# A graph network's edge loop on one Trainium2 core: the second layer's bias written into PSUM by ScalarE instead of by a TensorE product

### What does this kernel compute?

```python
radial = _gaussian_smearing(distances)                          # 50 Gaussians per edge
edge_features = jnp.concatenate([x[row], x[col], radial], axis=-1)
h = silu(edge_features @ Wm1 + bm1)
h = silu(h @ Wm2 + bm2)
messages = h @ Wm3 + bm3
out = jax.ops.segment_sum(messages, col, num_segments=x.shape[0])
u = silu(jnp.concatenate([x, out], axis=-1) @ Wu1 + bu1)
u = u @ Wu2 + bu2
u = silu(u @ Wi1 + bi1)
return u @ Wi2 + bi2
...
x = _layernorm(x + _L0_gnn_ref(x, edge_index, edge_attr_16, edge_weight, ...), axis=-1)
```

### What was edited?

A bias tile `b2_all`, the bias repeated on all 128 partitions, is loaded by one more DMA. From half group 2 on, ScalarE copies it into the second layer's bank (128 partitions x 512) in step h, behind the Gaussians' Exp, once `h2` of h-2 has been made; TensorE leaves its bias product out and waits for that fill instead of for `h2`. The first two half groups keep the product. The loads counted by `weights_loaded` become 17.

```diff
+        b2_all = sb("b2_all", [P, D])
...
+            sp.dma_start(b2_all[:, :], row_of(bm2).broadcast_to([P, D])).then_inc(weights_loaded, 16)
...
-                pe.wait_ge(weights_loaded, 16 * 16)
+                pe.wait_ge(weights_loaded, 17 * 16)
...
-            def second_tiles(k, tiles):
-                nc.tensor.matmul(l2_ps[k][:, 0:tiles * D], ones_bf[0:3, :],
-                                 b2_rhs[:, 0:tiles, :].rearrange("p t d -> p (t d)"), start=True, stop=True)
+            def second_tiles(k, tiles, filled=False):
+                if not filled:
+                    nc.tensor.matmul(l2_ps[k][:, 0:tiles * D], ones_bf[0:3, :],
+                                     b2_rhs[:, 0:tiles, :].rearrange("p t d -> p (t d)"), start=True, stop=True)
                 for j in range(tiles):
                     mm = nc.tensor.matmul(l2_ps[k][:, j * D:(j + 1) * D], h1[:, k, j * TILE:(j + 1) * TILE],
                                           w2half[:, :], start=False, stop=True, skip_group_check=True)
...
                 if later(h, 2):
-                    pe.wait_ge(h2_ready, h - 1)
-                second_tiles(k % 2, half_edges(h) // TILE).then_inc(l2_done, 1)
+                    pe.wait_ge(b2_filled, h - 1)
+                second_tiles(k % 2, half_edges(h) // TILE, later(h, 2)).then_inc(l2_done, 1)
...
                 if loops(h) or h + 2 < H:
                     gaussians(h + 2, (k + 2) % SLOTS)
+                if later(h, 2) and (loops(h) or h < H):
+                    act.wait_ge(h2_ready, h - 1)
+                    nc.scalar.activation(l2_ps[k % 2][:, :].rearrange("p (t d) -> p t d", d=D),
+                                         b2_all[:, :].rearrange("p (a d) -> p a d", a=1).broadcast_to([P, HT, D]),
+                                         ACT.Copy).then_inc(b2_filled, 1)
```

More of the change, by code:

```diff
@@ L253, in gnn_kernel @@
         l2_done = sem("l2_done")
+        b2_filled = sem("b2_filled")
         tanh2_done = sem("tanh2_done")
@@ L979, in _ @@
                 copy_turned(h)
-            act.wait_ge(weights_loaded, 16 * 16)
+            act.wait_ge(weights_loaded, 17 * 16)
             for c in range(NCH):
@@ L1117, in _ @@
                                       bank[6 + q][:, 0:4 * G].rearrange("p (j g) -> p g j", g=G)).then_inc(tables_done, 1)
-            dve.wait_ge(weights_loaded, 16 * 16)
+            dve.wait_ge(weights_loaded, 17 * 16)
             nc.vector.tensor_scalar(w2half[:, :], w2[:, :], 0.5, None, ALU.mult)
```

### Where does the old version spend its time?

The page is one execution under the profiler, slowest core; times in us unless marked ns, Lnnn a source line. Parts: engine busy times, 40 slices in busy tenths (PEclk is TensorE's granted clock), DMA queues, the critical chain, the costliest instruction groups (busy, mean ns, idle before and its releaser), DMA issues.

```text
span 1043.2 us, 21638 instructions
## 1 busy us (share of the span) xinstructions
PE 928.9 (89%) x6111; PEld 703.4 (67%) x6111; DVE 631.9 (61%) x1332; ACT 524.5 (50%) x875; POOL 764.7 (73%) x803
## 2 busy tenths in 40 slices
PE   6599999999989989989988998999998788888885
PEld 5358777776767766766766776776876566565554
DVE  5665686667556557557557556465566555565555
ACT  2365565545535545545545445444545555465554
POOL 6477777777777777777777777777777777777772
PEclk8799999999989999999999999998999999899996
DMA  9744443334434434434434434344334334343322
GB/s 193 189 125 100 110 126 104 107 109 113 112 89 111 108 96 111 112 92 113 112 90 113 112 89 110 93 109 110 94 108 110 105 97 107 92 110 99 100 71 63
DMA packets 68152, 112.52 MB, mean 108 GB/s; under 512 B 20545, under 2 KB 43602, under 8 KB 68134
## 3 DMA queue, kind: packets, MB, share of 16 engines
q1 hardware_dynamic: 37894, 58.95, 20.3%
q0 software_dynamic: 25184, 51.63, 19.8%
q10 hardware_dynamic: 5056, 1.73, 0.8%
HBM read 106.44 MB, written 5.79 MB: 108 GB/s over the span
## 4 chain that ended last, share of the span: by engine, by line
POOL 56%; issue 20%; PE 14%; DMA 5%; DVE 2%; ACT 1%; POOLq 1%; SPq 0%; DVEq 0%; ACTq 0%
POOL rows L536 56%; PE bank L702 3%; PE bank L709 3%; DMA rows<-p_rows,index 2%; PE bank L723 2%; PE bank L688 2%; PE bank L697 2%; DMA base_row<-base_i 1%; PE bank L706 1%; DMA dst_i<-in_dst_dram 1%; PE bank L647 1%; DMA near<-rel_rows 1%; ACT th L941 0%; POOLq L533 0%; PE bank L680 0%
## 5 line engine op out<-in xcount | busy, mean ns | idle before, releaser
L536 POOL DMA_INDIRECT rows<-p_rows,index x771 | 741.9, 962 | 247.4 <-issue 223.5
L941 ACT ACTIVATE th<-bank 128x512 f32<-128x512 f32 x202 | 120.4, 596 | 411.5 <-PE bank L702 411.3
L1241 DVE SCALAR_TENSOR_TENSOR h<-th,bank 128x512 f32<-128x512 f32 x202 | 138.6, 686 | 293.3 <-ACT th L941 290.1
L709 PE MATMUL bank<-w2half,h 128*128 128x128 f32 x1612 | 238.3, 292 | 0.0
L709 PEld LDWEIGHTS bank<-w2half,h 128*128 128x128 f32 x1612 | 199.5, 195 | 47.1 <-issue 46.9
L723 PE MATMUL bank<-hot,h 128*128 128x64 f32 x1612 | 210.3, 274 | 0.0
L702 PE MATMUL bank<-feat,left 128*128 128x512 f32 x404 | 210.0, 602 | 0.0
L723 PEld LDWEIGHTS bank<-hot,h 128*128 128x128 f32 x1612 | 199.1, 194 | 0.0
L697 PE MATMUL bank<-ident,rows 128*128 128x128 f32 x771 | 123.1, 282 | 79.0 <-DMA rows<-p_rows,index 78.5
L1256 DVE SCALAR_TENSOR_TENSOR h<-th,bank 128x512 f32<-128x512 f32 x202 | 137.8, 682 | 66.2 <-ACT th L951 54.5
L894 ACT ACTIVATE feat<-near,offset 128x512 f32<-128x512 f32 x202 | 143.9, 713 | 10.3 <-DMA near<-rel_rows 10.3
(11 more groups left out here) (147 smaller groups left out, 435.3 us busy)
## 6 DMA issues: line engine op xcount, KB each, us to landing
near<-rel_rows SPq DMA_DIRECT2D x101, 256.0 KB
near<-in_edge_weight_dram SPq DMA_DIRECT2D x100, 200.0 KB
rows<-p_rows,index POOLq DMA_INDIRECT x771
left<-q_rows SPq DMA_DIRECT2D x101, 32.0 KB
p_rows<-p_out SPq DMA_DIRECT2D x6, 256.0 KB
q_rows<-q_out SPq DMA_DIRECT2D x6, 256.0 KB, 3.9
src_b<-src_rows ACTq DMA_DIRECT2D x20, 64.0 KB
out_dram<-p_out SPq DMA_DIRECT2D x5, 256.0 KB, 2.5
```

Source lines behind the costliest of these rows:

```text
L536: nc.gpsimd.indirect_dma_start(rows[:, s, j, :], None, table, bass.IndirectOffsetOnAxis(ap=index[:, s, j:j + 1], axis=0)).then_inc(gathere ...
L709: mm = nc.tensor.matmul(l2_ps[k][:, j * D:(j + 1) * D], h1[:, k, j * TILE:(j + 1) * TILE], w2half[:, :], start=False, stop=True, skip_grou ...
L941: nc.scalar.activation(th1[:, k % 2, 0:size], pre_ps[k % 2][:, 0:size], ACT.Tanh, scale=0.5)\
L1241: nc.vector.scalar_tensor_tensor(out=h1[:, k % 2, 0:size], in0=th1[:, k % 2, 0:size], scalar=1.0, in1=pre_ps[k % 2][:, 0:size], op0=ALU.ad ...
```

### How fast was the old version?

| | |
|---|---|
| median of 3 runs | 1044.08 us (1041.57 to 1047.41) |
| the profiled execution's own time, its span | 1045.21 us, 1043.2 us |
| TensorE products, busy | 928.9 us, 89% |
| TensorE weight loads, busy | 703.4 us, 67% |
| GpSimd, busy | 764.7 us, 73% |
| VectorE, busy | 631.9 us, 61% |
| ScalarE, busy | 524.5 us, 50% |
| mean granted clock of TensorE | 0.965 |
| chain that ended last | GpSimd 56%, issue 20%, TensorE 14%, DMA 5% |

### What did the forecast say?

GpSimd's 771 gathers were taken to bound the kernel: 39.2 us start, 962.5 us of steps, about 12 us for long gathers and 28.3 us tail, given as 1043 us; net some 0.5 us earlier. Predicted 1043.5 us, range 1038.5 to 1048.5.

### Faster or slower?

The kernel now needs 1.8% more time.

The kernel with the change took 1064.71 us (median of 4 runs, 1062.74 to 1066.32) beside 1044.76 us of the kernel before: a ratio of 1.0183 as it was recorded, 95% interval 1.0149 to 1.0217 (the two medians divided give 1.0191; the ratios recorded with the experiments lie up to 0.0013 under such quotients). It is slower by 20 us. The profiled span grew from 1043.2 to 1063.0 us.

The account below looks back on a forecast made before the run.

Parts of the forecast that it names:

- the allowance for gathers that take longer than usual: Edge loop, GpSimd: about 12 us added for long gathers, from mean 962 against median 947 ns.
- GpSimd's gathers set the end: Edge loop: GpSimd, not TensorE, sets the end; one of 771 gathers starts every 1.25 us, index waits only 11.3 us.
- TensorE's 78 us are no gain: Edge loop, TensorE: some 200 bias products of 0.39 us go, 78 us, turning into waits for gathered rows.
- the fill costs the end little: ScalarE: 200 fills of about 0.6 us, 120 us on top of 524; loop about 3.4 us, shorter than 4.9.
- the start: Before the edge loop's gathers: 39.2 us up to the first gather of projected rows.
- 770 steps of 1.25 us: Edge loop, GpSimd: gather-to-gather steps, each 0.947 us median plus 0.30 us fixed gap, 962.5 us in all.
- a tail behind the last gather: From the last gather's start at 1014.9 to the span's end: 28.3 us; two bias products fewer there, about 0.7 us.
- they could shrink with less work on TensorE: GpSimd's long gathers: up to 12 us faster if they come from work TensorE's loss thins out; faster 0.13.
- the slower side: Edge loop: fill or falling clock holds the index back 0.05 us per half: 10 us, 1054 us; slower 0.09.
- its four terms: Whole span: 39.2 us to first gather, 962.5 us of steps, about 12 us long gathers, 28.3 us after; given as 1043.
- its net gain of 0.5 us: Whole kernel: about 0.7 us saved after the last gather, perhaps 0.4 us given back by one more DMA issue before the loop.

### Why was the prediction wrong?

The prediction was that the time stays (1043.5 us, range 1038.5 to 1048.5); it rose from 1044.8 to 1064.7 us. The step that failed is the allowance for gathers that take longer than usual: taken over unchanged as 12 us, it became 31 us.

**Right: GpSimd's gathers set the end, and TensorE's 78 us are no gain.** The prediction said that 771 gathers of projected rows follow each other with hardly a wait, so that the 78 us of bias products would turn into waits of TensorE. So it was: 0.94 us and a gap of 0.30 us each, the same idle time ahead of the gathers after the change (247.1 against 247.4 us), and 150 us of TensorE's waiting for gathered rows instead of 79.

**Right: the fill costs the end little.** It took 0.597 us, as estimated from the tanh of the same shape, 119 us in all. ScalarE's busy time rose by less than the 120 us put down for it, from 524.5 to 603.7 us. GpSimd's waits for an index did not grow (9.4 against 11.3 us). With the fill in place and a bias product that nothing reads put back on TensorE, the kernel took 1048.4 us, 1.0022 of the kernel before (0.9997 to 1.0046).

**Wrong: the term for long gathers, taken as a constant 12 us.** The prediction added up the start, 770 steps of 1.25 us, "about 12 us for long gathers" and a tail behind the last gather. The start and the steps held; the tail, 28.3 us, grew by 1.1 us instead of shrinking by 0.7. The excess of 771 gathers over the usual 0.947 us grew from 12 to 31 us (741.9 and 761.0 us against 730.1), and this is nearly the whole loss. The 12 us were read off as the difference of mean and median (962 against 947 ns), without a cause for it; the prediction even allowed that they could shrink with less work on TensorE, where they grew. What it named for the slower side, an index held back by the fill or by a lower clock, did not occur. Two small slips: its four terms add up to 1042.0 us and not to 1043, and its net gain of 0.5 us is 0.7 less 0.4, so 0.3; neither matters beside 19 us.

**The main cause.** More gathers started while VectorE was in one of its two large TENSOR_TENSOR compares (they make the one-hot masks `hot` and `src_hot`), both inputs in SBUF, and such a gather is held up for about what the compare has still to run. Between 60 and 795 us, 59 gathers started so before the change and 110 after it; 35 and 85 of them took over 1.0 us, and none of the others did (521 and 457). The gathers' busy time went from 741.9 to 761.0 us, 19.1 us of the span's 19.8. With the compares' second input moved to PSUM, the changed kernel took 1036.7 us and the unchanged one 1036.5 us: 28 and 8 us less, and no difference between them that the runs can tell. In these kernels 87 and 85 gathers of the same stretch still started in a compare, and none was long.

The Trainium skill's page "SBUF — State Buffer" (section "Who interferes with whom") says that a VectorE instruction with two SBUF inputs contends with a GpSimd instruction that reads SBUF, since its second input comes through the read interface that the two engines share. The traces agree: all long gathers, 44 before the change and 106 after it, started in a VectorE instruction with two SBUF inputs, none in a compare with one input in PSUM, nor among the 107 gathers of the kernel before that started, outside a compare, within the SCALAR_TENSOR_TENSOR that makes `h2` from `th2` and PSUM (0.948 us at most).

The same section of the Trainium skill says that the order of issue decides which of the two is blocked. The traces bear this out only for starts that lie close together. Of the gathers that started 0.03 us or more behind a compare's start and with at least 0.14 us of it to go, every one was held (149 in the two kernels, over the whole run). Where the two started within 0.025 us of each other, the gather took its usual 0.94 us and the compare was longer: 18 such `hot` compares of the two kernels took 0.700 to 0.745 us where no other took over 0.691, and 4 `src_hot` compares 0.848 to 0.875 us where no other took over 0.822. A compare that started later in a running gather cost neither of them anything. One reading, not tested, is that a gather reads SBUF only for a moment near its start.

**What moved the compares.** The missing bias product, not the fill: with the bias product left out and no fill at all the kernel took 1062.0 us, 94 of its gathers over 1.0 us. VectorE's compares follow TensorE and ScalarE; GpSimd keeps its own beat of 1.25 us. Compares run for 4 x 0.68 + 5 x 0.82 = 6.8 us of the 38.8 us that 31 gathers take, 18%, so at random some 100 of the 570 to 580 gathers would start in one (an estimate). After the change 110 did, before it 59. The kernel before stood in a good phase: in 113 of its 172 compares no gather started, after the change in 61 of 171. Why was not tested, nor whether the product's time or the lower clock that came with its loss (0.92 against 0.965) moved the compares. One reading, only argued: two of its steps took 7.38 us before the change (second-layer products at 94.53 and 101.91 us in the chain of work) against six gathers' 7.50, so that compares drift slowly past the gathers, while a TensorE that often waits for rows takes up a fresh phase each time. Against this as the whole story stands the unchanged kernel with the compares' input in PSUM: TensorE is as busy there (697 us of 60 to 795, against 692), and yet 85 gathers start in a compare and not 59. So the hold-ups, which shift the gathers behind them, may themselves be part of what kept the phase good; this is argued too.

**The clock did not cost the time by itself.** The mean granted clock fell from 0.965 to 0.92 with the change, and was 0.94 in the changed kernel with the compares' input in PSUM, against 0.971 in the unchanged one with it: the same time in both. Only a part in moving the compares is left for it, as said.

### What carries over to other kernels?

When one engine issues work back to back, split its sum into the usual length and the excess, and ask for each long instance what another engine was running at its start; the excess can depend on phase, and then any change elsewhere, even work taken away, moves the time. Where GpSimd issues gathers all the time, give VectorE's large two-input instructions one input from PSUM, if a bank that nothing else writes is free: here that was worth 8 us to the kernel before and 28 us to the changed one, and made the two equal. Giving more slack to an engine that already has some gave nothing here; it cost 17 to 20 us.

### What did the runs show of the hardware?

- A TENSOR_TENSOR of 128x512 or 128x640 f32 with both inputs in SBUF holds up an indirect DMA that GpSimd starts in it: 1.46 us instead of 0.94 us where the compare of 0.68 us had begun 0.05 us earlier. In the changed kernel, 80 gathers were held with over 0.25 us of the compare left to run; their excess over 0.944 us was that rest less 0.126 us in the mean, and less 0.122 to 0.130 in nine of ten. With one input from PSUM none is held (0 of 172 long), and the compare takes no longer (0.680 and 0.812 us against 0.686 and 0.818 in the changed kernel).
- The hold-up goes the other way, and is small, where the two start within 0.025 us of each other: the compare is then up to 0.06 us longer (22 compares of the two kernels) and the gather is not (0.940 to 0.947 us). With one input from PSUM the compare is not longer either (13 such starts, 0.680 to 0.681 and 0.809 to 0.816 us).
- Leaving out 200 products of 0.39 us, with nothing in their place, made this kernel slower by 1.6% (1.32% to 1.92%).
